# A Mamba block with a mixture-of-experts block: the last convolution block of the first sequence on TensorE, x loaded in halves, and another order of the opening steps

**Profiler page.** The page is one execution under the profiler, slowest core; times in us unless marked ns, Lnnn a source line. Parts: engine busy times, 40 slices in busy tenths (PEclk is TensorE's granted clock), DMA queues, the critical chain, the costliest instruction groups (busy, mean ns, idle before and its releaser), DMA issues. The chain is left out here.

```text
span 439.2 us, 6186 instructions; the slowest of 8 cores (430.9 to 439.2 us)
## 1 busy us (share of the span) xinstructions
PE 383.8 (87%) x2039; PEld 302.7 (69%) x2039; DVE 326.6 (74%) x498; ACT 242.8 (55%) x382; POOL 248.1 (56%) x260
## 2 busy tenths in 40 slices
PE   7998898799999888975679469987999999999984
PEld 5445766566778687864568358765888778888873
DVE  3846999998999999899997956385376554453356
ACT  2658784878975738786376311765453326263332
POOL 0013595988995497997778350476466434425430
PEclk9876788768888888989699979999999999999998
DMA  7210014384724112245729893100000000001001
GB/s 191 82 51 2 0 36 86 88 165 99 162 43 95 45 26 46 51 103 113 164 53 191 197 267 107 49 1 0 1 1 1 0 1 1 0 14 35 0 1 49
DMA packets 11183, 28.76 MB, mean 65 GB/s; under 512 B 1712, under 2 KB 7088, under 8 KB 9104
## 3 DMA queue, kind: packets, MB, share of 16 engines
q0 software_dynamic: 2304, 16.78, 18.9%
q1 hardware_dynamic: 8848, 11.59, 9.4%
HBM read 10.48 MB, written 1.11 MB: 26 GB/s over the span
## 5 line engine op out<-in xcount | busy, mean ns | idle before, releaser
L785 DVE TENSOR_TENSOR_SCAN h<-da,bx_ps 128x512 f32<-128x512 f32 x128 | 150.5, 1202 | 3.9 <-PE ht_ps L893 2.4
L427 POOL TENSOR_SCALAR v<-u_t,bc 128x512 f32<-128x512 f32 x126 | 88.3, 802 | 33.0 <-PE bx_ps L893 29.9
L570 ACT ACTIVATE da<-delta,a_neg 128x512 f32<-128x512 f32 x128 | 86.7, 717 | 14.2 <-DVE h L785 14.0
L893 PE MATMUL bx_ps<-ident,v 128*128 128x128 f32 x512 | 85.6, 302 | 5.0 <-DVE h L785 4.0
L893 PEld LDWEIGHTS bx_ps<-ident,v 128*128 128x128 f32 x512 | 69.0, 156 | 25.3 <-issue 18.6
L893 PE MATMUL ht_ps<-ident,h 128*128 128x128 f32 x368 | 64.6, 306 | 24.5 <-DVE h L785 11.4
L1520 POOL TENSOR_TENSOR f_aw<-f_a,f_rw_all 128x512 f32<-128x512 f32 x31 | 40.1, 1296 | 66.4 <-DVE f_aw_parts L1969 40.2
L893 PEld LDWEIGHTS ht_ps<-ident,h 128*128 128x128 f32 x368 | 47.6, 155 | 32.6 <-DVE h L785 29.3
L1982 DVE TENSOR_TENSOR f_a<-f_silu,bx_ps 128x512 f32<-128x512 f32 x32 | 21.9, 685 | 59.2 <-PE bx_ps L2048 36.4
L2048 PE MATMUL bx_ps<-f_x_t,f_w 128*128 128x512 f32 x192 | 50.8, 399 | 0.6 <-DVE f_a L1982 0.6
L401 POOL TENSOR_TENSOR hc<-h,cb 128x1024 f32<-128x1024 f32 x18 | 42.2, 2361 | 1.5 <-issue 1.5
(11 more groups left out here) (234 smaller groups left out, 620.9 us busy)
## 6 DMA issues: line engine op xcount, KB each, us to landing
y_ds<-hc POOLq DMA_DIRECT2D x9, 1024.0 KB, 8.2
part_sum<-part POOLq DMA_DIRECT2D x4, 1024.0 KB, 8.3
f_raw_w<-in_w_f SPq DMA_DIRECT2D x5, 576.0 KB, 11.8
cb<-c_rows SPq DMA_DIRECT2D x9, 256.0 KB, 3.9
part_sum<-work_b POOLq DMA_DIRECT2D x2, 1024.0 KB, 12.6
x<-in_x SPq DMA_DIRECT2D x2, 512.0 KB, 6.3
w_in<-in_w_in SPq DMA_DIRECT2D x2, 512.0 KB, 7.1
part_sum<-work_a POOLq DMA_DIRECT2D x1, 1024.0 KB, 10.7
```

The lines of the kernel that those rows point to most:

```text
L427: nc.gpsimd.tensor_scalar(v[:, n % 2, j], u_t[:, par, j], bc[:, par, j, n:n + 1], 1.0, ALU.mult, ALU.mult).then_inc(v_ready, 1)
L570: nc.scalar.activation(da[:, n % 2, i], delta[:, par, i], ACT.Exp, scale=a_neg[:, i, n:n + 1])\
L785: nc.vector.tensor_tensor_scan(h[:, n % 2, i], da[:, n % 2, i], bx_ps[i][:, :], 0.0, ALU.mult, ALU.add).then_inc(scan_done, 1)
L893: last = nc.tensor.transpose(out[:, i * P:(i + 1) * P], b, ident[:, :])
```

**Starting point.**

| What | Value |
|---|---|
| time, median of 3 | 437.23 us |
| profiled execution, its own time | 440.96 us |
| its span on the slowest core | 439.2 us |
| spans of the 8 cores | 430.9 to 439.2 us |
| busy share: PE, DVE, ACT, POOL | 87%, 74%, 55%, 56% |
| 128 scans, VectorE | 150.5 us, 1202 ns each |
| granted clock of the slowest core, and of the 8 | 0.895, 0.895 to 0.967 |

**Computes.**

```python
# x: (16, 512, 256); D_INNER = 512, D_STATE = 16, DT_RANK = 64, K = 4 taps
xz = layernorm(x) @ W_in.T
xc, z = split(xz)                                  # 512 channels each
xc = silu(causal_depthwise_conv(xc, conv_w) + conv_b)
dBC = xc @ W_x.T                                   # low rank: 64 + 2 * 16 columns
delta = softplus(dBC[..., :64] @ W_dt.T + b_dt)
hs = scan(exp(delta * A), delta * Bm * xc)         # over the 512 positions
y = einsum(hs, Cm) + Dp * xc
x = x + layernorm((y * silu(z)) @ W_out.T)
x = x + layernorm(moe_lora_ffn(layernorm(x)))      # not touched
```

**Modification.** x of the first sequence is loaded in two halves, and mean, variance and rstd are taken per half. Block 3 of the convolution is computed by TensorE: ScalarE builds four diagonal matrices of the taps and copies the raw projection to SBUF, TensorE multiplies the shifted copy by each diagonal and adds up in the same bank; silu then reads PSUM and adds the bias. Of the four absolute values in softplus, three are computed by VectorE as 2 relu(t + b) - t, with b given to the exponential as a bias. The lists of the opening steps are reordered, z later among them; 24 warming transposes instead of 21 at the start, 6 instead of 4 before dt, and 16 instead of 20 at the end. The waits that count taps are renumbered by taps_to.

```diff
+def taps_to(s, c):
+    return (TAPS - 1) * (DC * s + c - (1 if DC * s + c > FLIPPED_TAPS else 0))
...
-        sp.dma_start(x2[:, 0], x_v[0]).then_inc(xs_loaded[0], 16)
+        sp.dma_start(x2[:, 0, 0:2], x_v[0][:, 0:2]).then_inc(x_half_loaded, 16)
+        sp.dma_start(x2[:, 0, 2:4], x_v[0][:, 2:4]).then_inc(xs_loaded[0], 16)
...
+        def first_raw():
+            act.wait_ge(xin_done, DC)
+            nc.scalar.activation(raw_last, bx_ps[DC - 1][:, :], ACT.Copy).then_inc(tap_ready, 1)
+        def first_diagonals():
+            for k in range(TAPS):
+                nc.scalar.activation(diag[:, k], ident[:, :], ACT.Copy, scale=conv_w[:, DC - 1, k:k + 1]).then_inc(diag_ready, 1)
...
         def first_silu(c):
+            if c == FLIPPED_TAPS:
+                act.wait_ge(taps_done, 1)
+                nc.scalar.activation(xc[:, 0, c], bx_ps[c][:, :], ACT.Silu, bias=conv_b[:, c:c + 1]).then_inc(xc_ready, 1)
...
         def first_exp(c):
+            if c in ABS_ON_DVE:      # blocks 0, 1, 2
+                act.wait_ge(abs_first, ABS_ON_DVE.index(c) + 1)
+                nc.scalar.activation(sp_abs[:, c], sp_abs[:, c], ACT.Exp, bias=b_dt[:, c:c + 1], scale=-1.0).then_inc(exp_ready, 1)
...
+        first_diagonals()
         first_conv(0)
         first_conv(1)
         first_conv(2)
+        first_raw()
         first_silu(0)
-        first_conv(3)
...
+        def first_abs(c):            # VectorE
+            dve.wait_ge(relu_ready, c + 1)
+            nc.vector.scalar_tensor_tensor(sp_abs[:, c], sp_relu[:, c], 2.0, bx_ps[c][:, :], ALU.mult, ALU.subtract).then_inc(abs_first, 1)
         def first_relu(c):
             dve.wait_ge(dt_done, c + 1)
-            dve.wait_ge(abs_ready, c + 1)
+            if c not in ABS_ON_DVE:
+                dve.wait_ge(abs_ready, c + 1 - len(ABS_ON_DVE))
...
+        def first_taps(_):           # TensorE
+            pe.wait_ge(diag_ready, TAPS)
+            pe.wait_ge(tap_ready, DC)
+            for back in range(TAPS):
+                last = nc.tensor.matmul(bx_ps[DC - 1][:, back:T], diag[:, TAPS - 1 - back], raw_last[:, 0:T - back],
+                                        start=back == 0, stop=True, skip_group_check=True)
+            last.then_inc(taps_done, 1)
...
-WARM_AT_START = 21
-START_ACT = [('abs', 0), ('abs', 1), ('exp', 0), ('ln', 0), ('bc', 0), ('exp', 1), ('ln', 1), ('abs', 2), ('exp', 2), ('ln', 2), ('u', 0), ('abs', 3), ('decay', 0), ('exp', 3), ('u', 1), ('ln', 3), ('decay', 1), ('decay', 2), ('u', 2), ('u', 3), ('decay', 3), ('norm', 0)]
-START_DVE = [('a', 0), ('conv', 0), ('conv', 1), ('conv', 2), ('conv', 3), ('z', 0), ('centre', 0), ('relu', 0), ('delta', 0), ('relu', 1), ('z', 1), ('delta', 1), ('relu', 2), ('relu', 3), ('delta', 2), ('z', 2), ('z', 3), ('delta', 3), ('stats', 1), ('v', 0), ('xs', 1)]
-START_PE = [('z', 0), ('low', 0), ('low', 1), ('low', 2), ('z', 1), ('low', 3), ('warm', 4), ('dt', 0), ('dt', 1), ('dt', 2), ('dt', 3), ('bc', 0), ('z', 2), ('u', 0), ('z', 3), ('u', 1), ('u', 2), ('u', 3), ('last', 20)]
+WARM_AT_START = 24
+START_ACT = [('exp', 0), ('ln', 0), ('bc', 0), ('exp', 1), ('abs', 3), ('ln', 1), ('exp', 2), ('exp', 3), ('ln', 2), ('u', 0), ('u', 1), ('ln', 3), ('decay', 0), ('decay', 1), ('decay', 2), ('decay', 3), ('u', 2), ('u', 3), ('norm', 0)]
+START_DVE = [('a', 0), ('conv', 0), ('conv', 1), ('conv', 2), ('centre', 0), ('relu', 0), ('abs', 0), ('relu', 1), ('relu', 2), ('abs', 1), ('abs', 2), ('delta', 0), ('z', 0), ('z', 1), ('delta', 1), ('relu', 3), ('delta', 2), ('z', 2), ('stats', 1), ('delta', 3), ('z', 3), ('v', 0), ('xs', 1)]
+START_PE = [('taps', 0), ('low', 0), ('low', 1), ('low', 2), ('z', 0), ('low', 3), ('warm', 6), ('dt', 0), ('dt', 1), ('dt', 2), ('dt', 3), ('bc', 0), ('z', 1), ('z', 2), ('u', 0), ('u', 1), ('z', 3), ('u', 2), ('u', 3), ('last', 16)]
```

More of the change, by code:

```diff
@@ L83, in turn_done @@
     return PS_TO[m] + max(on_act(m, SHARED[m][i][k], i) for i in range(DC)) + 1
+FLIPPED_TAPS = DC - 1
+ABS_ON_DVE = (0, 1, 2)
+def taps_to(s, c):
+    return (TAPS - 1) * (DC * s + c - (1 if DC * s + c > FLIPPED_TAPS else 0))
 LORA_SCALE = 2.0
@@ L158, in mamba_phase @@
     work_b = sb("work_b", [P, DC, T])
+    diag = y_acc[:, 0].rearrange("p (k d) -> p k d", k=TAPS)
+    raw_last = y_acc[:, 3]
     wo_stats = y_acc[:, 1, 0:6 * DC].rearrange("p (c k) -> p c k", c=DC)
@@ L180, in mamba_phase @@
     xs_loaded = [sem(f"xs_loaded{s}") for s in range(SEQS)]
+    x_half_loaded = sem("x_half_loaded")
+    diag_ready = sem("diag_ready")
+    taps_done = sem("taps_done")
+    abs_first = sem("abs_first")
     dve_passed = sem("dve_passed")
@@ L467, in norm @@
             if q == RSTD:
[L468 to L471, removed]
+                for half in range(2 if s == 0 else 1):
+                    js = slice(2 * half, 2 * half + 2) if s == 0 else slice(0, TT)
+                    act.wait_ge(mv_done, 2 * half + 2 if s == 0 else TT * (s + 1))
+                    nc.scalar.activation(lnv[:, js], mv[:, js, 1], ACT.Ln, bias=eps[:, 0:1]).then_inc(lnv_done, 1)
+                    act.wait_ge(lnv_done, s + half + (1 if s == 0 else 2))
+                    nc.scalar.activation(rstd[:, js], lnv[:, js], ACT.Exp, scale=-0.5).then_inc(rstd_done, 1)
         def prep(s, par, q):
@@ L496, in prep @@
                     gate_silu(s - 1, 1 - par)
-                act.wait_ge(conv_step, (TAPS - 1) * DC * (s + 1))
+                act.wait_ge(conv_step, taps_to(s + 1, 0))
                 nc.scalar.activation(xc[:, par], xc[:, par], ACT.Silu).then_inc(xc_ready, 1)
@@ L528, in prep @@
                     .then_inc(relu_ready, 1)
-                act.wait_ge(abs_ready, DC * s + c + 1)
+                act.wait_ge(abs_ready, DC * s + c + 1 - len(ABS_ON_DVE))
                 nc.scalar.activation(sp_abs[:, c], sp_abs[:, c], ACT.Exp, scale=-1.0).then_inc(exp_ready, 1)
@@ L629, in first_conv @@
                                  scale=conv_w[:, c, TAPS - 1:TAPS]).then_inc(tap_ready, 1)
-        def first_silu(c):
-            act.wait_ge(conv_step, (TAPS - 1) * (c + 1))
-            nc.scalar.activation(xc[:, 0, c], xc[:, 0, c], ACT.Silu).then_inc(xc_ready, 1)
+        def first_raw():
[4 more added lines that the diff above has]
+                nc.scalar.activation(diag[:, k], ident[:, :], ACT.Copy, scale=conv_w[:, DC - 1, k:k + 1]).then_inc(diag_ready, 1)
+        def first_silu(c):
+            if c == FLIPPED_TAPS:
+                act.wait_ge(taps_done, 1)
+                nc.scalar.activation(xc[:, 0, c], bx_ps[c][:, :], ACT.Silu, bias=conv_b[:, c:c + 1]).then_inc(xc_ready, 1)
+            else:
+                act.wait_ge(conv_step, (TAPS - 1) * (c + 1))
+                nc.scalar.activation(xc[:, 0, c], xc[:, 0, c], ACT.Silu).then_inc(xc_ready, 1)
         def first_abs(c):
@@ L641, in first_exp @@
         def first_exp(c):
-            act.wait_ge(abs_ready, c + 1)
-            nc.scalar.activation(sp_abs[:, c], sp_abs[:, c], ACT.Exp, scale=-1.0).then_inc(exp_ready, 1)
+            if c in ABS_ON_DVE:
+                act.wait_ge(abs_first, ABS_ON_DVE.index(c) + 1)
+                nc.scalar.activation(sp_abs[:, c], sp_abs[:, c], ACT.Exp, bias=b_dt[:, c:c + 1], scale=-1.0).then_inc(exp_ready, 1)
+            else:
+                act.wait_ge(abs_ready, c + 1 - len(ABS_ON_DVE))
+                nc.scalar.activation(sp_abs[:, c], sp_abs[:, c], ACT.Exp, scale=-1.0).then_inc(exp_ready, 1)
         def first_ln(c):
@@ L721, in conv_tap @@
             else:
-                dve.wait_ge(conv_step, (TAPS - 1) * (DC * s + c) + back - 1)
+                dve.wait_ge(conv_step, taps_to(s, c) + back - 1)
             nc.vector.scalar_tensor_tensor(xc[:, par, c, back:T], xin[:, 0:T - back],
@@ L796, in main, with normalise @@
                         early(DC * n + i)
-        def normalise(s):
-            dve.wait_ge(rstd_done, s + 1)
+        def normalise(s, js=range(TT)):
             if begun(MC * s):
                 dve.wait_ge(xn_tp, MC * s)
-            for j in range(TT):
+            for j in js:
+                dve.wait_ge(rstd_done, j // 2 + 1 if s == 0 else s + 2)
                 nc.vector.tensor_scalar(xs[:, j], x2[:, s, j], mv[:, j, 0:1], rstd[:, j:j + 1],
@@ L815, in first_delta @@
                 nc.vector.tensor_tensor(u[:, c], delta[:, 0, c], xc[:, 0, c], ALU.mult).then_inc(u_ready, 1)
+        def first_abs(c):
+            dve.wait_ge(relu_ready, c + 1)
+            nc.vector.scalar_tensor_tensor(sp_abs[:, c], sp_relu[:, c], 2.0, bx_ps[c][:, :], ALU.mult, ALU.subtract)                .then_inc(abs_first, 1)
         def first_relu(c):
             dve.wait_ge(dt_done, c + 1)
-            dve.wait_ge(abs_ready, c + 1)
+            if c not in ABS_ON_DVE:
+                dve.wait_ge(abs_ready, c + 1 - len(ABS_ON_DVE))
             nc.vector.tensor_scalar(sp_relu[:, c], bx_ps[c][:, :], b_dt[:, c:c + 1], 0.0, ALU.add, ALU.max).then_inc(relu_ready, 1)
@@ L856, in stats_of, with stats_at @@
                 norm(s, q)
```

(17 more changed lines are left out.)

**Effect.** Slower: a run takes 1.5% more time than it did.

The kernel after the change took 451.97 us (median of 4 timed executions, 444.05 to 460.14) against 436.92 us for the kernel before. The ratio, after over before, is 1.0153, with a 95% interval of 1.0081 to 1.0225; the executions that count lie at 443.7 to 444.8 us. In the second session of the experiments the same kernel gave 1.0163 (1.0124 to 1.0202), in the third 1.0055 (1.0011 to 1.0099). It is slower, by 0.5 to 1.6%.

The account below looks back on a forecast made before the run. The serial chain to the first scan was taken as the bound, with VectorE busy almost without a break after it. 2.2 us later (0.5 gain included) less 0.8 and 1.8 gave 0.4 us earlier: 437.0 us, range 434.8 to 439.5.

Parts of the forecast that it names:

- the sum: Before the first scan: dt_raw 2.2 us later, less 0.8 and 1.8 us, gives 0.4 us earlier, if nothing stalls.
- the tap products stand ahead of the low-rank product: TensorE, opening: four products of 1.04 us each before the low-rank product; dt_raw starts near 27.6 us, 2.2 us later.
- a wait of 0.6 us: TensorE, after the projection: it waits for a copy of 0.6 us before the tap products.
- what comes back behind dt_raw: Between dt_raw and the first scan: 0.8 us at the first relu and at most 1.8 us on VectorE taken back.
- 0.8 us at the first relu: Softplus, behind dt_raw: the first relu no longer waits for an absolute value, 0.8 us saved.
- at most 1.8 us: VectorE, first relu to v: waits of 2.71 and 3.7 us go, work rises to 13.8 of 15.6 us.
- x in halves brings the projection forward: Head: normalised x about 1 us earlier, but w_in issued 0.5 us later, so the projection gains perhaps 0.5 us.
- what moves the first scan moves the end by as much: From the first scan at 47.80 us VectorE is almost always busy, so its start moves the end about as much.
- Its rival to the slower side: Clock falls to 1.2 GHz earlier, under taps and low-rank products: some 5 us more, 442 us; slower by over 1%: 0.08.

**Why the prediction was wrong.**

The forecast was no change, 437.0 us with a range to 439.5; measured were 444 us, 1.53% more (0.81 to 2.25%). The main cause of this outcome is that TensorE's granted clock falls to 0.81 in the opening on at least two cores in most executions of the changed kernel and stays there until past 100 us, and such a core sets the time. In one session all 4 executions of the changed kernel had cores at a mean clock of 0.89, with a mean span of 440.8 us beside 435.3 us for cores at 0.96, while of the kernel before 6 of 8 executions had none. That is about 5.5 us. In another session the four executions of the changed kernel without such a core took 437.0 to 438.8 us and the four with one 442.3 to 444.3, while 20 executions of the kernel before, none of them with such a core, took 436.2 to 439.0. So where no core was held at 0.81 the forecast time came out, but not for the reason that was given: that the sum fits there is luck, as the points below show.

The second cause, about 2 us net on cores of equal mean clock (435.3 against 433.1 us, in another session 434.9 against 433.2), is the time of the tap products on TensorE, of which nothing comes back later.

Point by point (dt_raw is ScalarE's copy of the finished low-rank product, which everything up to the first scan waits for):

- Right: the tap products stand ahead of the low-rank product and delay dt_raw. The prediction had 4.2 us of products, a wait of 0.6 us and dt_raw 2.2 us later; on the slowest profiled cores the products took 4.45 us, the wait 0.78 us, and dt_raw came 3.0 us later (28.29 against 25.29 us), on average of the four cores at 0.89 of each profile 2.3 us later (28.16 against 25.83). The changed kernel with only the convolution of block 3 put back on ScalarE and VectorE took 436.0 us against 438.5 for the kernel before; moving only the taps in the kernel before cost 3.0 us; and making the products with nobody using the result cost as much as using it (444.15 against 444.05 us).
- Failed: what comes back behind dt_raw. The prediction took back 0.8 us at the first relu and "at most 1.8 us" on VectorE from the first relu to v, "if nothing stalls", and used both in full. The 0.8 us came: the first relu began 2.05 us after dt_raw on the slowest core, instead of 2.90. The 1.8 us did not; that stretch became longer. The 15.57 us from which it was worked out belong to core 3 of the kernel before, which ran from 29 to 35 us at 0.50 (1.2 GHz). The other seven cores of that same execution needed 13.6 us at 0.81 and 13.0 us at or near full clock, less than the 13.8 us of VectorE work that the prediction itself expected after the change. After the change it is 14.8 us at 0.81 and 14.1 at 1.00, 1.1 to 1.2 us more: VectorE is busy for 3 us more (12.92 against 9.99 us; the prediction had 13.8 against 10.9), and v still waits 0.87 us for the copy of the turned u, one z copy before it 0.61 us for TensorE. Together with the 0.8 us, the way from dt_raw to the first scan is about 0.2 us longer than on the cores without the 1.2 GHz stretch; where the prediction took back 2.6 us and had the first scan 0.4 us earlier, it came 2.1 us later on average of the four cores at 0.89 (49.05 against 46.98). The stretch from first relu to v, on core 3 of the kernel before, core 5 of the same, and core 7 after (length, busy time of PE, PEld, DVE, ACT, POOL, granted clock, DMA share, GB/s):

```profile
28.19:43.76 15.57, 13.57 (x42) 7.27 (x41) 9.95 (x20) 11.79 (x20) 4.45 (x4) 0.65 0.13 35
```

```profile
28.07:41.68 13.61, 11.02 (x41) 6.31 (x40) 9.99 (x20) 11.69 (x20) 4.46 (x4) 0.78 0.12 40
```

```profile
30.34:45.13 14.79, 13.24 (x44) 6.58 (x44) 12.92 (x24) 10.74 (x19) 3.89 (x3) 0.81 0.11 36
```

- Right in direction: x in halves brings the projection forward. Over the eight cores of the profiled executions it began at 8.40 to 9.52 us instead of 9.38 to 10.98, 1.2 us earlier on average, more than the 0.5 us of the prediction, which let w_in hold it back; on three of the eight cores w_in did.
- Not quite kept: that what moves the first scan moves the end by as much. On the profiled cores at 0.96 the first scan came 0.6 us later and the end 1.6 us (means of four); where the other 1 us arises was not followed.
- The step that failed in the first place: the clock. The sum has no term for it. The prediction took the slowest core of one profiled execution as the kernel and compared it with the median of all. That execution took 440.96 us and had four cores at 0.90, at 0.81 from 15 us on; the median is 437.23 us, and 35 of 39 later executions of the kernel before had no core under 0.94. So that cores would be held at 0.81 more often, and that this alone costs over 5 us, could not appear in it. Its rival to the slower side was a fall of the clock too, but as a fall to 1.2 GHz under the taps, at 5 us and 442 us: that the sum came near is luck, the form was another. The rows show a granted clock of 0.81, between the two levels of 1.2 and 2.4 GHz, held from about 14 us until well past 100 us, and in the changed kernel the taps start after the fall (0.83 in the stretch of 13 to 17 us, taps at 16.92 us).

The level agrees with what the Trainium skill states in "TensorE: Matmul & The Clock Gate", section "Seeing it yourself": a peak-current limit takes the clock to 13/16, 81.2%, while cores of a die run dense matmuls. By that rule, the whole die is held, and for as long as the load lasts. The traces disagree: two cores of a die ran at 0.81 while the other two kept 1.00 in the same stretch, and from 300 to 430 us a core that had been held ran at 1.00 with TensorE busy for 126 of 130 us. The measurement decides.

What stays open is which part makes the held fall frequent. With the taps taken out 6 of 7 executions still had cores at 0.89, with the old warming 4 of 9, with the change 4 of 8, and with the kernel before none of 20 in the same session. As the fall begins at 13 to 15 us in the changed kernel, the absolute values and the orders behind it cannot begin it. What both trials share with the change up to that time is x in halves, by which the cores begin the projection earlier. That is a conclusion by elimination and not shown: the halves alone were not tried, and within one execution the cores that fell had not begun earlier than the others (8.99 against 8.92 us on average in the profile after). Nor do the taps or the warming get a clean bill: either may add to what the halves do. Nor is it known what decides how long the level is held: in one session all eight traced cores of three kernels fell to 0.81 as well and were back at 1.00 by 35 us. The share of executions with cores at 0.89 also differs by session, and so by chip, from all of 4 to 4 of 8 for the same kernel.

**What to carry to other kernels.**

Read a stretch at the clock that it ran at: on the slowest core of the profile the way from the first relu to v took 15.57 us because some of it ran at 1.2 GHz, on its neighbours 13.0 to 13.6, and a saving worked out from the first was none. Work moved off an engine gains nothing if that engine then waits: VectorE lost 2.2 us of taps and stood idle for 9.04 us, while TensorE, without a gap for 10 us, got 4.45 us in front of the product that everything waits for. Before predicting from one profiled execution, compare its own time with the median and look at the clock of every core: if it lies near the top of the range, the rows tell of the worst cores. And compare variants at equal granted clock, core by core; here the taps cost 2.5 to 3.5 us in both sessions in which they were taken out, moved alone or doubled, while the ratios of the whole kernel went from 1.0055 to 1.0163. A mean clock over the span hides how long a fall lasted; that takes windows.

**What the runs showed of the hardware.**

A core whose granted clock was 0.81 from about 14 us until past 100 us took 5.4 to 6.9 us longer than its neighbours at 0.96, of 435 (means per kernel and session); in the pair of cores compared, with 6.9 us between their ends, 4.2 us had been lost by the first scan and the rest by the end of the scans. After 300 us the same cores ran at 1.00 again. How long the level is held seems to matter more than that it comes: on another chip four cores at 0.81 for about 15 us ended 1.4 us after four that had it for 4 to 5 us (437.1 against 435.7). Cores with a low mean came in pairs (0 and 1, 2 and 3, 4 and 5, 6 and 7), not in whole dies only.

Mean and slowest core can move differently: with no low core, the change raised the mean span by 1.5 us (434.7 against 433.2) but the slowest core by 0.4 us (435.9 against 435.5, means over 4 and 20 executions). A likely reason, not tested by itself, is that x in halves helps most the cores that got x last: the latest projection began at 9.52 instead of 10.98 us in the two profiles, the earliest at 8.40 instead of 9.38.
